# Thresholds, gate and second norm of a token tower: the same values with other operations, and a new order of stages

## The chip, the cores and the metric

One core of a Trainium2 chip runs the whole program. Its engines are PE (matrix products into eight PSUM banks, with PEld for its weight loads), DVE (vector work), ACT (functions and copies), POOL (here powers, and the DMAs with computed addresses) and SP (the other DMAs). The metric is the device time of one execution in microseconds, the median of several runs.

## What is computed

16 sequences of 128 tokens, width 128, float32. The reference, cut to what matters here:

```python
x   = layer_norm(emb[ids] + pos) * g1 + b1
a, g = split(conv1d(x, conv_w) + conv_b)           # three taps, two halves
h   = layer_norm(a * sigmoid(g) + x) * g2 + b2
n   = layernorm(h)
s_q = (n @ Wq.T >= 0.25); s_k = (n @ Wk.T >= 0.25); s_v = (n @ Wv.T >= 0.3)
h   = h + (causal & (s_q @ s_k.T > 0.1)) @ s_v
xf  = layernorm(h)
y   = sum over the two best of 16 experts of w_e * (gelu(xf @ W1[e] + b1[e]) @ W2[e] + b2[e])
out = h + xf + y
```

## The kernel before

The 16 sequences are four groups of four, so a stage of a group works on tiles of 128 x 512. The program has two parts. In the **front**, each group g goes through some 30 stages on four engines, in this order: the lookup of the first normed rows as two products (`lookup`, stage x0) and their sum on DVE (`make_x1`, x1); two halves of the convolution, six products each (`conv`, convg into bank 2 and conva into bank 3); the gate; the row centring of the sum (`centre_z`, zc, bank 4); mean squares on ACT (sq1), the power -1/2 on POOL (rs1), the scaling on DVE (zhat), the turn back to columns on PE (turnb, bank 0) and ACT's h0; the same again for the attention's norm (h0c, sq2, rs2); the projections of q and k (qk, banks 5 and 6), the thresholds (diag on DVE, thr on PE), the comparisons (spikeqk), v (bank 0 again) and its comparison (spikev), the score, the mask, the sum over v (attn), h1; the third norm (h1c, sq3, rs3, xf, copy); the router (logits), the choice of two experts (`choose` on DVE), the counting of places (`rank` on PE), the row addresses (`slots_of` on DVE, stage slot). Four stages scatter0 to scatter3 then issue on POOL two DMAs each (L414), which write 128 rows to their experts' places in DRAM: 8 DMAs a group, 32 in all.

In the **tile part**, 48 tiles of 128 rows are read back (xt), multiplied by their expert's weights on PE (L1031, L1044, L1054) and written to `parts`; a short last part sums and stores. SP waits for all 32 scatters before it reads the first tile. Between the parts PE runs 24 products that nobody reads (L1019), and ACT computes the exponentials for the experts' weights (L520) and loads Gelu's table.

What each engine does next in the front is fixed when the program is built: `front` sorts all stages of an engine by a start time from the table `STAGES` (one number per stage and group) and calls them in that order. An engine never passes a stage that waits. A stage waits on semaphores for its inputs, and for the bank or buffer that it overwrites.

The places that the change touches:

- **Gate** (ACT `gate_tanh` L475, `gate_a` L480; DVE `glu` L620). The sigmoid is written as a tanh: ACT makes tanh(g/2) from bank 2 and (a + bias)/2 from bank 3, and DVE makes (tanh + 1) times that. `cols_half` holds the halved biases. Tanh needs a function table, loaded once just ahead of the first one.
- **Second norm's sum** (PE `centre_z`, L902 and L903). The sum of gate output u and x1 is never formed: for each of four sequences PE adds two products into one place of bank 4, u with the centring matrix and x1 with the centring matrix. That is eight products a group; a float32 product runs as two passes, so the trace has 16.
- **Thresholds** (PE `threshold`, L938 and L939). q and k stay open sums in banks 5 and 6; the row scales on a diagonal, times a matrix of -0.25, are added to both, and DVE compares with 0 (`spikes_qk`, L641 and L643).
- **v** (PE `project_v`, L944) waits for ACT to have read bank 0 (`ms_ready[1]`).

```python
order = [(start, g, stage) for stage in program for g, start in enumerate(STAGES[stage])]
for _, g, stage in sorted(order):
    program[stage](g)
```

## Time and profile before

| | |
|---|---|
| median of 3 runs | 222.5 us (221.88 to 222.59) |
| the profiled execution, its own time | 224.36 us |
| its span, first to last instruction | 222.6 us |
| mean granted clock of PE | 0.832 of full speed |
| busy: PE, PEld, DVE, ACT, POOL | 165.8, 116.3, 84.8, 77.9, 103.0 us |
| instructions: PE, DVE, ACT, POOL | 888, 270, 299, 138 |
| the chain that ended last | PE 63%, POOL 10%, issue 9%, DVE 8%, DMA 6%, ACT 2% |

The profiled execution took 1.9 us more than the median of the runs; 1.76 us of its time lie outside the span. No engine is busy all the time: PE is the busiest with 74%. The front ends at about 135 us, the tiles run from 138 to 196 us, the rest is the last writes and sums. Shares of the whole span say little about a change in the front; the rows below are read stage by stage. In the chain, "issue" is time in which the engine waited for nothing that the profile shows. PEclk is the granted clock as a share of 2.4 GHz; 0.50 is 1.2 GHz.

### The profile page before, as it was taken

What the parts mean: (1) busy time and instruction counts of PE and PEld (TensorE: products, weight loads), DVE (VectorE), ACT (ScalarE), POOL (GpSimd) and SP (SyncE); (2) the same over time, 40 slices, a digit from 0 to 9 for tenths busy, and PEclk for the clock granted to TensorE, in tenths of its full rate; (3) what the DMA queues carried; (4) which work ended last, traced back from release to release, by engine and by line L of the source; (5) the groups of instructions that cost most, each with busy time, mean ns of one, the idle gap of its engine ahead of it and who ended that gap; (6) DMA issues with size and microseconds to landing.
All of it is one profiled execution on the core that took longest, in us unless ns stands there. A gap on an engine that the chain in (4) does not pass through costs nothing.

```text
span 222.6 us, 3532 instructions
## 1 busy us (share of the span) xinstructions
PE 165.8 (74%) x888; PEld 116.3 (52%) x888; DVE 84.8 (38%) x270; ACT 77.9 (35%) x299; POOL 103.0 (46%) x138
## 2 busy tenths in 40 slices
PE   5967689999999968868649900999999999960000
PEld 3423346484566655554536300887787799950000
DVE  2173021221616363284679520134344423220085
ACT  2100412322233442153330300365665578740150
POOL 7000002004031246767777771077777777777070
PEclk9996955969999995999555875599999999996555
DMA  3499700000000001101114511234344432100496
GB/s 69 99 347 295 273 3 0 0 0 1 0 0 3 0 1 35 39 15 36 49 36 146 161 50 49 59 104 116 101 111 123 113 107 64 30 17 12 139 240 188
DMA packets 23779, 18.00 MB, mean 81 GB/s; under 512 B 4093, under 2 KB 21571, under 8 KB 23632
## 3 DMA queue, kind: packets, MB, share of 16 engines
q1 hardware_dynamic: 20048, 12.96, 21.5%
q0 software_dynamic: 2560, 4.27, 5.8%
q10 hardware_dynamic: 1152, 0.54, 0.9%
q8 instruction: 8, 0.13, 0.3%
q14 instruction: 11, 0.09, 0.1%
HBM read 11.30 MB, written 7.51 MB: 84 GB/s over the span
## 4 chain that ended last, share of the span: by engine, by line
PE 63%; POOL 10%; issue 9%; DVE 8%; DMA 6%; ACT 2%; SPq 1%; DVEq 0%; POOLq 0%
PE bank L1054 12%; PE bank L884 11%; PE bank L1044 10%; POOL slots L414 6%; PE bank L919 5%; POOL parts L428 3%; PE bank L902 3%; PE bank L1031 3%; PE bank L876 2%; PE bank L903 2%; DMA work_a<-parts 2%; PE bank L877 2%; PE bank L932 2%; PE bank L933 2%; DVE work_c L802 2%
## 5 line engine op out<-in xcount | busy, mean ns | idle before, releaser
L428 POOL DMA_INDIRECT parts<-work_a,xt x48 | 47.3, 985 | 24.3 <-DVE work_a L785 17.3
L414 POOL DMA_INDIRECT slots<-stage,slot_of x32 | 32.6, 1019 | 10.6 <-issue 8.7
L536 ACT ACTIVATE act_hT<-bank,tile_b 128x128 f32<-128x128 f32 x96 | 30.1, 364 | 20.1 <-PE bank L1044 20.1
L405 POOL TENSOR_SCALAR meansq_e<-meansq 128x4 f32<-128x4 f32 x12 | 2.8, 233 | 70.6 <-ACT squares L488 70.6
L1054 PE MATMUL bank<-w_sb,act_hT 128*128 (+1 forms) x192 | 32.5, 292 | 1.4 <-issue 0.3
L1054 PEld LDWEIGHTS bank<-w_sb,act_hT 128*128 128x128 f32 x192 | 25.5, 193 | 7.6 <-issue 7.2
L785 DVE TENSOR_TENSOR work_a<-bank,fb_bc 128x128 f32<-128x128 f32 x48 | 14.0, 292 | 36.7 <-PE bank L1054 36.7
L884 PE MATMUL bank<-x1T,convw_sb 128*128 128x512 f32 x48 | 24.4, 658 | 1.2 <-DVE x1T L613 1.2
L488 ACT ACTIVATE squares<-bank 128x128 bf16<-128x128 f32 x48 | 12.6, 285 | 29.6 <-PE bank L903 15.3
L1031 PE MATMUL bank<-ident,xt 128*128 128x128 f32 x48 | 13.8, 288 | 11.3 <-DMA xt<-slots 11.3
L1044 PE MATMUL bank<-xtT,tile_w 128*128 128x128 f32 x128 | 21.1, 291 | 0.3 <-issue 0.3
L1044 PEld LDWEIGHTS bank<-xtT,tile_w 128*128 128x128 f32 x128 | 18.1, 205 | 0.7 <-issue 0.7
L526 ACT ACTIVATE xtT<-bank 128x128 f32<-128x128 f32 x48 | 13.3, 278 | 11.9 <-PE bank L1031 11.9
L884 PEld LDWEIGHTS bank<-x1T,convw_sb 128*128 128x128 f32 x48 | 10.0, 216 | 12.7 <-issue 12.7
L780 DVE COPY tile_w<-w_sb 128x256 f32 x32 | 10.4, 325 | 12.2 <-PE bank L1044 9.9
L1031 PEld LDWEIGHTS bank<-ident,xt 128*128 128x128 f32 x48 | 7.2, 150 | 12.1 <-DMA xt<-slots 12.1
L488 ACT ACTIVATION_READ_ACCUMULATOR squares<-bank 128x1 f32 x48 | 10.3, 215 | 0.0
L1044 PE MATMUL bank<-xtT,w_sb 128*128 128x128 f32 x64 | 9.8, 275 | 0.0
L876 PE MATMUL bank<-onehot,emb_g 16*128 16x512 f32 x8 | 5.4, 756 | 4.8 <-issue 3.1
L919 PE MATMUL bank<-centre,h1T 128*128 128x128 f32 x32 | 6.5, 364 | 3.2 <-DVE h1T L664 3.2
L406 POOL TENSOR_TENSOR scale_of<-meansq_e,minus_half 128x4 f32<-128x4 f32 x8 | 8.3, 1041 | 0.7
L902 PEld LDWEIGHTS bank<-centre,work_a 128*128 128x128 f32 x32 | 6.8, 258 | 3.2 <-issue 3.2
(184 smaller groups left out, 256.6 us busy)
## 6 DMA issues: line engine op xcount, KB each, us to landing
xt<-slots SPq DMA_DIRECT2D x48, 66.0 KB, 1.9
w_sb<-in_L_ffn_W_dram SPq DMA_DIRECT2D x1, 2048.0 KB, 9.9
fb_bc<-in_L_ffn_b_dram SPq DMA_DIRECT2D x1, 1024.0 KB, 6.2
work_b<-parts SPq DMA_DIRECT2D x4, 256.0 KB, 3.7
work_a<-parts SPq DMA_DIRECT2D x4, 256.0 KB, 5.3
out_dram<-work_c SPq DMA_DIRECT2D x4, 256.0 KB, 2.4
parts<-work_a,xt POOLq DMA_INDIRECT x48, 2.3
slots<-zero_rows SPq DMA_DIRECT2D x9, 66.0 KB, 6.0
```

What stands on the lines that cost most here:

```text
L414: pool.indirect_dma_start(out=slots, out_offset=bass.IndirectOffsetOnAxis(ap=slot_of[:, g, k, s:s + 1].bitcast(U32), axis=0), in_=stage[:, ...
L428: pool.indirect_dma_start(out=parts, out_offset=bass.IndirectOffsetOnAxis(ap=xt[:, u, ROW_PLACE:ROW_PLACE + 1].bitcast(U32), axis=0), in_= ...
L488: last = act.activation(blocks(squares[:, which, g, :], s), blocks(src, s), ACT.Square, scale=P ** -0.5, accum_out=meansq[:, which, g, s:s ...
L526: act.activation(xtT[:, j % HB, :], bank[j % XB][:, 0:P], ACT.Copy).then_inc(t_xT, 1)
L536: last = act.activation(act_hT[:, b, c, :], bank[2 + b][:, c * P:(c + 1) * P], ACT.Gelu, bias=tile_b1[:, c, j:j + 1])
L785: dve.tensor_tensor(y_sb[:, u, :], bank[5 + b][:, 0:D], flat(fb2_bc[:, expert_of(j), :]), ALU.add).then_inc(t_y, 1)
L884: last = pe.matmul(by_seq(bank[3 - half][:]), convw_sb[:, w, half * D:(half + 1) * D], x1T[:, g, :, w:w + L], start=(w == 0), stop=(w == T ...
L902: pe.matmul(blocks(bank[4], s), blocks(work["u"][:, g, :], s), centre[:], start=True, stop=False)
L919: last = pe.matmul(blocks(dst, s), blocks(rows[:, g, :], s), centre[:], start=True, stop=True)
L1031: pe.transpose(bank[j % XB][:, 0:P], xt[:, u, 0:D], ident[:]).then_inc(t_xT_psum, 1)
L1044: last = pe.matmul(bank[2 + b][:, c * P:(c + 1) * P], w1[:, c * P:(c + 1) * P], xtT[:, b, :], start=True, stop=True)
L1054: last = pe.matmul(bank[5 + j % 2][:, 0:D], act_hT[:, b, c, :], flat(w2_sb[:, expert_of(j), c, :]), start=(c == 0), stop=(c == 1))
```

## The change

Four things change, all in the front.

- The gate is ACT's Sigmoid, one activation a group, and DVE reads the other half from bank 3 and adds its bias: (a + bias) * gate in one instruction. ACT's second activation and the halved biases go. The lookup of the next group, which overwrites bank 3, now waits for DVE's result u.
- DVE adds u and x1 into `z`, and PE centres z by four products a group in place of eight.
- One threshold product a group, of the scales and a matrix of 0.25, goes to bank 0; ACT copies it to SBUF (`evacuate_thresholds`); DVE compares banks 5 and 6 with the copy. q and k are closed sums. v, which overwrites bank 0, waits for that copy.
- `STAGES` is another table, so each engine's order is another one.

```diff
-        STAGES = dict(onehot=(9.2, 9.9, 10.7, 13.0), x0=(10.1, 17.2, 24.2, 31.5), x1=(11.4, 18.4, 25.3, 33.5),
+        STAGES = dict(onehot=(13.8, 15.2, 14.5, 16.0), x0=(14.7, 27.1, 41.2, 58.0), x1=(16.9, 29.3, 43.3, 60.2),
...
-                act.activation(work["tanh"][:, g, :], bank[2][:], ACT.Tanh, scale=0.5,
-                               bias=cols_half[:, 1:2]).then_inc(tanh_ready, 1)
-
-            def gate_a(g):
-                act.wait_ge(conva_psum, g + 1)
-                act.activation(work["a"][:, g, :], bank[3][:], ACT.Identity, scale=0.5,
-                               bias=cols_half[:, 0:1]).then_inc(a_ready, 1)
+                act.activation(work["gate"][:, g, :], bank[2][:], ACT.Sigmoid, bias=cols[:, CG]).then_inc(gate_ready, 1)
...
+            def evacuate_thresholds(g):
+                act.wait_ge(th_psum, g + 1)
+                act.activation(work["threshold"][:, g, :], bank[0][:], ACT.Copy).then_inc(th_ready, 1)
...
-                dve.wait_ge(tanh_ready, g + 1)
-                dve.wait_ge(a_ready, g + 1)
-                dve.scalar_tensor_tensor(out=work["u"][:, g, :], in0=work["tanh"][:, g, :], scalar=1.0,
-                                         in1=work["a"][:, g, :], op0=ALU.add, op1=ALU.mult).then_inc(u_ready, 1)
+                dve.wait_ge(gate_ready, g + 1)
+                dve.wait_ge(conva_psum, g + 1)
+                dve.scalar_tensor_tensor(out=work["u"][:, g, :], in0=bank[3][:], scalar=cols[:, CA],
+                                         in1=work["gate"][:, g, :], op0=ALU.add, op1=ALU.mult).then_inc(u_ready, 1)
+                dve.wait_ge(u_ready, g + 1)
+                dve.tensor_tensor(by_seq(work["z"][:, g, :]), by_seq(work["u"][:, g, :]), x1T[:, g, :, PAD:],
+                                  ALU.add).then_inc(z_ready, 1)
...
-                dve.wait_ge(qk_psum, 2 * g + 1)
-                dve.tensor_scalar(spike_q[:, g, :], bank[5][:], 0.0, None, ALU.is_ge)
                 dve.wait_ge(qk_psum, 2 * g + 2)
-                dve.tensor_scalar(spike_k[:, g, :], bank[6][:], 0.0, None, ALU.is_ge).then_inc(spikes_ready, 1)
+                dve.tensor_tensor(spike_q[:, g, :], bank[5][:], work["threshold"][:, g, :], ALU.is_ge)
+                dve.tensor_tensor(spike_k[:, g, :], bank[6][:], work["threshold"][:, g, :],
+                                  ALU.is_ge).then_inc(spikes_ready, 1)
...
-                for s in range(GS):
-                    pe.matmul(blocks(bank[4], s), blocks(work["u"][:, g, :], s), centre[:], start=True, stop=False)
-                    last = pe.matmul(blocks(bank[4], s), x1T[:, g, s, PAD:], centre[:], start=False, stop=True)
-                last.then_inc(zc_psum, 1)
+                centre_rows(bank[4], work["z"], g).then_inc(zc_psum, 1)
...
-                pe.matmul(bank[5][:], minus_th[:], work["diag"][:, g, :], start=False, stop=True).then_inc(qk_psum, 1)
-                pe.matmul(bank[6][:], minus_th[:], work["diag"][:, g, :], start=False, stop=True).then_inc(qk_psum, 1)
+                pe.matmul(bank[0][:], th_all[:], work["diag"][:, g, :], start=True, stop=True).then_inc(th_psum, 1)
...
-                pe.wait_ge(ms_ready[1], g + 1)
+
+                pe.wait_ge(th_ready, g + 1)
```

**The new order on PE, at the start.** Before, from the first convolution to the first centring of z (L884 is the convolution, L863 and L865 prepare the attention's and the router's weights, L876 and L877 are the lookup of group 1, L902 and L903 the centring of group 0):

```order
L884 MATMUL bank<-x1T,convw_sb 128x512 x6
L863 MATMUL bank<-wqkvT,centre 128x384
L865 MATMUL bank<-wr_sb,centre 128x16
L876 MATMUL bank<-onehot,emb_g 128x512
L877 MATMUL bank<-onehot,ones_f 128x512
L902 MATMUL bank<-centre,work_a 128x128
L903 MATMUL bank<-centre,x1T 128x128
```

Now the same place (L875 and L876 are the lookup, L862 and L864 the weights, L883 the convolution, L895 the centring):

```order
L854 MATMUL bank<-ident,wqkv 128x128 x3
L875 MATMUL bank<-onehot,emb_g 128x512
L876 MATMUL bank<-onehot,ones_f 128x512
L862 MATMUL bank<-wqkvT,centre 128x384
L864 MATMUL bank<-wr_sb,centre 128x16
L883 MATMUL bank<-x1T,convw_sb 128x512 x6
L895 MATMUL bank<-centre,work_d 128x128 x4
L875 MATMUL bank<-onehot,emb_g 128x512
L876 MATMUL bank<-onehot,ones_f 128x512
```

The weights' products have moved ahead of the first convolution, and the lookup of group 1 behind the centring of group 0.

**The new order on PE, ahead of the first row addresses.** Before, the last products ahead of rank of group 0 (L919 centres h0 of group 2, L951 is the score of group 1, L944 is v of group 2, the rows from L983 on are rank of group 0):

```order
L919 MATMUL bank<-centre,h0T 128x128 x4
L951 MATMUL bank<-spike_q,spike_k 128x128 x4
L944 MATMUL bank<-wqkvTc,h0T 128x128 x4
L983 MATMUL bank<-region_b,ones_row_b 128x64
L985 MATMUL bank<-chosen_b,before_b 128x64
L988 MATMUL bank<-chosen_b,ones_b 128x48
```

Now (L940 is v of group 1, L915 turns group 2 back, L947 is the score of group 1, L979 and L981 begin rank of group 0; L895 is h0 of group 2, L956 attn of group 1, L895 with work_d z of group 3):

```order
L940 MATMUL bank<-wqkvTc,h0T 128x128 x4
L883 MATMUL bank<-x1T,convw_sb 128x512 x3
L915 MATMUL bank<-ident,work_b 128x128 x4
L947 MATMUL bank<-spike_q,spike_k 128x128 x4
L979 MATMUL bank<-region_b,ones_row_b 128x64
L981 MATMUL bank<-chosen_b,before_b 128x64
L984 MATMUL bank<-chosen_b,ones_b 128x48
L984 MATMUL bank<-chosen_b,ones_b 128x32
L984 MATMUL bank<-chosen_b,ones_b 128x16
L987 MATMUL bank<-chosen_sum,ones_b 128x64
L895 MATMUL bank<-centre,h0T 128x128 x4
L956 MATMUL bank<-routed,spike_v 128x128 x4
```

Centring of z of group 3, centring of h0 of group 2 and v of group 2, which stood ahead of rank of group 0, now stand behind it. All other products that stood ahead of it still do.

**The new order on POOL.** Before, from the first scatters on (two rows L405 and L406 are one power, L414 the scatters; ahead of these rows stand eight powers):

```order
L414 DMA slots<-stage,slot_of 34944x132 x4
L405 TENSOR_SCALAR meansq_e<-meansq 128x4
L406 TENSOR_TENSOR scale_of<-meansq_e,minus_half 128x4
L414 DMA slots<-stage,slot_of 34944x132 x2
L405 TENSOR_SCALAR meansq_e<-meansq 128x4
L406 TENSOR_TENSOR scale_of<-meansq_e,plus_half 128x4
L414 DMA slots<-stage,slot_of 34944x132 x4
L405 TENSOR_SCALAR meansq_e<-meansq 128x4
L406 TENSOR_TENSOR scale_of<-meansq_e,minus_half 128x4
L414 DMA slots<-stage,slot_of 34944x132 x4
```

Behind them stand the last power and 18 scatters. Now, from the third scatter on (ahead stand two scatters of group 0, the power rs2 of group 2 and the power rs1 of group 3):

```order
L412 DMA slots<-stage,slot_of 34944x132 x2
L403 TENSOR_SCALAR meansq_e<-meansq 128x4
L404 TENSOR_TENSOR scale_of<-meansq_e,minus_half 128x4
L412 DMA slots<-stage,slot_of 34944x132 x6
L403 TENSOR_SCALAR meansq_e<-meansq 128x4
L404 TENSOR_TENSOR scale_of<-meansq_e,plus_half 128x4
L403 TENSOR_SCALAR meansq_e<-meansq 128x4
L404 TENSOR_TENSOR scale_of<-meansq_e,minus_half 128x4
L412 DMA slots<-stage,slot_of 34944x132 x10
L403 TENSOR_SCALAR meansq_e<-meansq 128x4
L404 TENSOR_TENSOR scale_of<-meansq_e,minus_half 128x4
L412 DMA slots<-stage,slot_of 34944x132 x12
```

Four powers stood behind the first scatter, and now six do. Behind the last power (rs3 of group 3) stood 18 scatters, and now 12 do.

## Rows read from the trace of the kernel before

**Rows 1.** The chain that ended last: start us, us, what.

```profile
133.90 2.29 DMA slots<-stage,slot_of
...
140.04 1.20 PE bank L1044 x4
```

**Rows 2.** POOL in order of time: start us, us, engine, line, [idle before].

```profile
84.47 1.36 POOL L414 DMA_INDIRECT slots<-stage,slot_of  x1 [1.12 <-DVE slot_of L706]
...
88.66 0.96 POOL L414 DMA_INDIRECT slots<-stage,slot_of  x1 [0.30 <-issue]
...
92.62 0.96 POOL L414 DMA_INDIRECT slots<-stage,slot_of  x1 [0.30 <-issue]
96.06 0.23 POOL L405 TENSOR_SCALAR meansq_e<-meansq 128x4 f32<-128x4 f32 x1 [2.48 <-ACT squares L488]
...
101.02 0.96 POOL L414 DMA_INDIRECT slots<-stage,slot_of  x1 [0.75 <-DVE slot_of L706]
...
110.06 0.23 POOL L405 TENSOR_SCALAR meansq_e<-meansq 128x4 f32<-128x4 f32 x1 [0.32 <-ACT squares L488]
...
132.63 0.96 POOL L414 DMA_INDIRECT slots<-stage,slot_of  x1 [0.31 <-issue]
133.90 0.96 POOL L414 DMA_INDIRECT slots<-stage,slot_of  x1 [0.30 <-issue]
```

**Rows 3.** All engines in order of time, 78 to 84 us.

```profile
80.63 1.16 PE L944 MATMUL bank<-wqkvTc,h0T 128*128 128x128 f32 x8 [1.01 <-ACT squares L488]
...
81.72 0.20 PE L983 MATMUL bank<-region_b,ones_row_b 1*128 1x64 bf16 x1
...
83.36 0.17 DVE L706 CAST slot_of<-slot_f 128x8 int32<-128x8 f32 x1
```

**Rows 4.** Stretches: busy us (instructions) by engine, then PE's granted clock.

```profile
32.32:35.89 3.57, 3.57 (x17) 3.57 (x17) 1.44 (x2) 0.00 (x0) 0.00 (x0) 0.50 0.00 0
45.18:48.69 3.51, 3.51 (x17) 3.51 (x17) 1.44 (x2) 0.00 (x0) 0.00 (x0) 0.51 0.00 0
59.84:61.56 1.72, 1.72 (x7) 0.76 (x5) 1.69 (x3) 0.78 (x1) 0.00 (x0) 1.00 0.00 0
76.55:78.34 1.79, 1.79 (x18) 1.78 (x16) 1.55 (x10) 0.30 (x2) 0.00 (x0) 1.00 0.02 5
78.34:79.23 0.89, 0.89 (x10) 0.88 (x9) 0.82 (x9) 0.00 (x0) 0.00 (x0) 1.00 0.00 0
79.45:81.72 2.27, 1.26 (x12) 0.97 (x9) 1.03 (x3) 2.27 (x17) 0.97 (x2) 1.00 0.00 0
```

**Rows 5.** PE in order of time, 14 to 31 us.

```profile
15.54 1.02 PE L877 MATMUL bank<-onehot,ones_f 16*128 16x512 f32 x2
...
18.22 6.94 PE L884 MATMUL bank<-x1T,convw_sb 128*128 128x512 f32 x12 [1.18 <-DVE x1T L613]
25.00 0.81 PE L863 MATMUL bank<-wqkvT,centre 128*128 128x384 f32 x2
...
28.64 2.04 PE L876 MATMUL bank<-onehot,emb_g 16*128 16x512 f32 x2 [2.70 <-issue]
```

**Rows 6.** Groups by line and shape, 15 to 95 us: busy us, mean ns.

```profile
L613 DVE SCALAR_TENSOR_TENSOR x1T<-bank,cols,work_c 128x512 f32<-128x512 f32 x4 | 3.0, 750 | 0.1
...
L480 ACT ACTIVATE work_d<-bank,cols_half 128x512 f32<-128x512 f32 x4 | 2.7, 687 | 12.0 <-PE bank L884 12.0
...
L635 DVE TENSOR_TENSOR work_d<-ident,scale_of 128x512 f32<-128x512 f32 x3 | 2.0, 681 | 0.0
```

**Rows 7.** All engines in order of time, 125 to 130 us.

```profile
126.09 1.28 ACT L522 ACT_TABLE_LOAD   x1
...
128.95 0.29 DVE L780 COPY tile_w<-w_sb 128x256 f32 x1 [0.92 <-issue]
```

**Rows 8.** The stretches view, between PE's last warm-up product and the tiles.

```profile
130.57:138.21 7.64, 0.00 (x1) 0.01 (x1) 0.48 (x2) 0.00 (x0) 3.37 (x4) 0.50 0.14 44
138.21:144.23 6.02, 5.14 (x21) 4.35 (x22) 0.79 (x3) 2.14 (x8) 0.00 (x0) 0.50 0.23 59
```

More of the change, by code:

```diff
@@ L87, in tower_kernel @@
         ones_f = sb("ones_f", [P, P])
-        minus_th = sb("minus_th", [P, P])
+        th_all = sb("th_all", [P, P])
         one_root = sb("one_root", [1, 1])
@@ new lines, in tower_kernel @@
+        STAGES = dict(onehot=(13.8, 15.2, 14.5, 16.0), x0=(14.7, 27.1, 41.2, 58.0), x1=(16.9, 29.3, 43.3, 60.2),
+                      convg=(18.6, 34.3, 48.9, 62.8), conva=(21.4, 31.0, 45.1, 66.6),
+                      gate=(21.6, 37.3, 51.8, 66.4), glu=(24.3, 38.3, 53.5, 69.5), zc=(26.0, 40.1, 55.2, 72.6),
+                      sq1=(27.3, 41.4, 57.4, 74.5), rs1=(29.6, 43.6, 59.7, 77.1), zhat=(31.3, 45.4, 61.7, 78.8),
+                      turnb=(33.8, 51.6, 69.3, 82.9), h0=(34.5, 52.7, 70.1, 84.7), h0c=(37.1, 54.1, 71.1, 85.7),
+                      sq2=(38.4, 55.4, 72.4, 87.0), rs2=(40.6, 57.6, 75.5, 91.6), qk=(38.2, 60.0, 73.7, 88.9),
+                      diag=(42.4, 59.4, 77.3, 93.4), thr=(43.3, 61.8, 78.2, 94.3), th=(44.5, 63.0, 79.5, 96.7),
+                      v=(47.8, 65.5, 80.5, 97.7), spikeqk=(46.1, 66.9, 80.5, 98.3),
+                      spikev=(49.1, 68.3, 81.9, 99.8), score=(52.2, 69.9, 82.1, 100.0),
+                      mask=(52.8, 71.1, 82.7, 101.4), attn=(53.7, 72.2, 83.6, 102.4),
+                      h1=(55.0, 72.8, 86.8, 102.9), h1c=(56.3, 76.1, 87.8, 103.9),
+                      logits=(57.4, 75.6, 90.7, 105.0), sq3=(59.5, 77.4, 89.1, 105.2),
+                      rs3=(61.7, 81.2, 93.2, 107.5), choose=(63.5, 83.4, 94.9, 109.2),
+                      xf=(63.8, 82.9, 94.9, 109.2), copy=(65.6, 85.5, 97.5, 111.1),
+                      rank=(70.3, 87.0, 98.8, 112.8), slot=(71.8, 87.9, 100.5, 113.7),
+                      scatter0=(78.6, 99.8, 111.6, 122.5), scatter1=(82.7, 94.7, 102.4, 117.4),
+                      scatter2=(85.3, 89.1, 104.9, 114.9), scatter3=(73.0, 97.3, 109.0, 120.0),
+                      weights=(13.0, 13.1, 13.2, 13.3), weightsc=(16.5, 16.51, 16.52, 16.53))
@@ L285, in flat @@
             return ap.rearrange("p o n -> p (o n)")
-        work = dict(pos=work_c, tanh=work_c, a=work_d, u=work_a, zhat=work_b, diag=work_d)
+        work = dict(pos=work_c, gate=work_c, u=work_a, z=work_d, zhat=work_b, diag=work_d, threshold=work_c)
         def zero_fill(eng, e):
@@ L453, in _ @@
             act.activation(root[:, 1, :], root[:, 0, :], ACT.Sqrt).then_inc(root_ready, 1)
-            act.activation(cols_half[:], cols[:, CA.start:CG.stop], ACT.Copy, scale=0.5).then_inc(cols_half_ready, 1)
-            act.wait_ge(cols_half_ready, 1)
             def weights(g):
@@ L470, in weights_c, with gate @@
                                    ACT.Copy).then_inc(qkvTc_ready, 1)
[L472 removed]
+            def gate(g):
                 act.wait_ge(convg_psum, g + 1)
[L475 to L481 removed]
+                act.activation(work["gate"][:, g, :], bank[2][:], ACT.Sigmoid, bias=cols[:, CG]).then_inc(gate_ready, 1)
             def mean_squares(which, full, src):
@@ L508, in copy_rows @@
                 act.activation(stage[:, 1, g, :, 0:D], stage[:, 0, g, :, 0:D], ACT.Copy).then_inc(staged, 1)
-            front(weights=weights, weightsc=weights_c, tanh=gate_tanh, a=gate_a,
+            front(weights=weights, weightsc=weights_c, gate=gate,
                   sq1=mean_squares(0, zc_psum, bank[4]), h0=evacuate_h0, sq2=mean_squares(1, h0c_psum, bank[0]),
-                  sq3=mean_squares(2, h1c_psum, bank[1]), xf=norm_h1, copy=copy_rows)
+                  th=evacuate_thresholds, sq3=mean_squares(2, h1c_psum, bank[1]), xf=norm_h1, copy=copy_rows)
             act.wait_ge(count_ready, 1)
@@ L892, in conv_a, with centre_rows @@
                 conv(0, g, conva_psum)
+            def centre_rows(dst, rows, g):
+                for s in range(GS):
+                    last = pe.matmul(blocks(dst, s), blocks(rows[:, g, :], s), centre[:], start=True, stop=True)
+                return last
             def centre_z(g):
-                pe.wait_ge(u_ready, g + 1)
+                pe.wait_ge(z_ready, g + 1)
                 if g == 0:
@@ L915, in turn_back @@
                 last.then_inc(zT_psum, 1)
-            def centre_rows(dst, rows, g):
-                for s in range(GS):
-                    last = pe.matmul(blocks(dst, s), blocks(rows[:, g, :], s), centre[:], start=True, stop=True)
-                return last
             def centre_h0(g):
```

37 lines of the change are left out of this document (9 added, 28 removed).

## Prediction

> **What bounds the kernel now.** I read the chain that ended last first. It runs mostly over PE while the front's groups are computed, and over POOL at the end: the last scatter is issued at 133.90, its DMA lands 2.29 us later, and the first experts' products start at 140.04 [rows 1]. So the front ends when POOL has issued its 32nd scatter; what PE does late in the front is beside it. Next I read POOL in order of time [rows 2]. From the first scatter at 84.47 to the end of the last at 134.86 (133.90 + 0.96) are 50.39 us. A scatter follows the one before after 1.27 us (133.90 - 132.63), so 32 of them are some 40 us: most of this stretch is POOL's own rate. The rest is four powers between scatters and three waits, of 2.48, 0.75 and 0.32 us; 0.30 of the middle one is the usual gap, so 3.25 us are lost. Two things can move the end: when the first scatter starts, and what stands between the scatters.
>
> What releases the first scatter? The row addresses of group 0 are ready at 83.53 (83.36 + 0.17) [rows 3]. They need rank of group 0, which PE starts at 81.72, right behind v of another group. PE waits ahead of that v for 1.01 us and is otherwise packed; group 0 waits here for work of groups 1 to 3 that stands ahead of it on PE. So I make a ledger of PE's work ahead of rank of group 0.
>
> **The change on PE, ahead of rank of group 0.** Centring of z: group 0 took 3.57 us and group 1 3.51 at a granted clock of 0.50, group 3 1.79 at full clock [rows 4]; group 2 ran at full clock too and I give it the same 1.79. Half the products stay in groups 0 to 2, and group 3's now stand behind rank. At the clock they ran at that is 1.79 + 1.76 + 0.89 + 1.79 = 6.2 us less, at full clock 0.89 x 3 + 1.79 = 4.5. Thresholds: both products of a group took 1.72 [rows 4]; one of two in groups 0 and 1 gives 2 x 0.86 = 1.7. Centring of h0 of group 2, 0.89, moves behind rank, and so does v of group 2 with its wait, 2.27 [rows 4]. The weights' products, 25.00 to 25.94 (28.64 less the wait of 2.70), move ahead of the first convolution, into PE's wait of 1.18 there [rows 5]: 0.9. Together 10.3 us at full clock, 12.0 as they ran.
>
> Against this stand waits of PE. Before, it waited 2.70 us for the first tanh with its table load [rows 5]; now the load runs under the convolution, and PE goes straight to the centring, which needs two DVE steps after the last half of the convolution. The same pattern, a step from a bank and a sum, is x1: from PE's lookup (15.54 + 1.02 = 16.56) to the convolution at 18.22 took 1.66 [rows 5]. So centring starts at 18.22 + 6.94 + 1.66 = 26.82, 1.82 after 25.00. The lookup of group 1 then stands behind it, so x1 of group 1, which lay beside the centring before, is waited for: 1.66. x1 of group 2 has one threshold product (0.86) beside it: 0.8 left. Waits: 1.82 + 1.66 + 0.80 - 2.70 = 1.6 us more. Rank of group 0 comes 8.7 us earlier with the products at full price, 10.5 as they ran.
>
> **The clock.** The row first: the same centring costs 3.57 at 0.50 and 1.79 at 1.00 [rows 4], and which products fall into a stretch at half clock is not fixed by their place. I take full price, 8.7, since taking products out of such a stretch moves others into it. The Trainium skill, "TensorE: Matmul & The Clock Gate", Part 1 (the clock gate), says that PE's clock is held down by default and that activity releases it; this speaks against a change that takes products from PE and leaves waits. The trace agrees so far: granted 0.50 while PE stood idle from 130.57 to 138.21, and for the first 6.02 us of the tiles [rows 8]. By that rule the sum would come out at the first rival's time.
>
> **The change on POOL.** The first scatter at 84.47 - 8.7 = 75.8. A power between scatters costs 1.43: from 88.66 to 92.62 are 3.96 with one power, two plain steps are 2.53 [rows 2]. There are two more of them behind the first scatter: +2.9. The three waits go, -3.25: the queue starts earlier, and what comes behind the first scatters (the norms of groups 2 and 3) is asked for later in the queue than it is made. Last scatter done at 75.8 + 50.4 + 2.9 - 3.2 = 125.8, 9.1 earlier.
>
> **What else.** DVE gets one sum a group, both operands in SBUF, 0.68 by the diagonal's row; the gate product now reads a bank and a column, 0.75 at most by the x1 row [rows 6]; the comparisons keep their shape. That is 0.75 x 4 = 3 us on an engine that is 38% busy, and the 1.43 per group that lies on the path is in the 1.66 above. ACT loses one activation of 0.69 and gains a copy of the same shape: nothing [rows 6]. The path from diagonal to comparison gets longer by the copy less one product, and v, whose wait is now for the copy, keeps PE behind it waiting where the copy is late; before rank of group 0 half a convolution stands between, which covers it. ACT needs one more table load ahead of the exponentials, 1.28 by Gelu's load; DVE's first copy of expert weights, at 128.95, hangs behind it [rows 7]. The last power of POOL starts at 110.06 and all 18 scatters behind it end 24.80 later [rows 2]; with 12 that is 17.2, so it starts at 108.6, 1.5 earlier. The copy comes at 128.95 - 1.5 + 1.28 = 128.7, the products that need it at 140.04 - 9.1 = 130.9: covered by 2.2.
>
> The tiles: PE's warm-up products end 1.5 earlier, the tiles start 9.1 earlier, so PE idles some 3 us between and no longer 10.7. The 5.14 us that PE was busy at half clock there [rows 8] could shrink by up to 2.6; at the other end nothing changes. I take 0.3, near the lower end, as tile reads and ACT's steps stand between those products.
>
> **Sum.** -9.1 - 0.3 = -9.4 us. The profiled execution, 224.36 us (span 222.6, 1.76 around it), would be 215.0. Its time is 1.86 above the median of the runs, 222.5; from the median the change gives **213.1 us**.
>
> **Rivals.**
> *Half clock.* PE's new waits cost one more stretch at half clock ahead of rank. Priced by the stretch of 6.02 [rows 8], PE does half its work there: 3.0 us later, 216.1. For it: four waits where PE had one long and few short ones. Against: the first convolution already runs partly at half clock, and the work that remains is packed.
> *POOL's waits come back.* The powers rs2 of group 2 and rs1 of group 3 now stand right behind two scatters; PE centres h0 of group 2 only behind rank of group 0. If POOL waits as long as before, +3.25: 216.4. The 0.94 us from the addresses (83.53) to the first scatter and two steps of 1.27 give 3.5 us for the centring (0.89) and the squares behind it, hence I think it is just covered.
> *No change.* The first scatter is not held by PE but by DVE's choice or the third norm of group 0: then it stays at 84.47, and only the queue's sum counts, -0.4: 222.1. The ledger speaks against it: in the new order the third norm's products and the choice stand well ahead of rank.
> *Slower: the round trip over bank 0.* Threshold product, ACT's copy, v, its comparison and the next group's turn back all use bank 0 in turn. If in each of three rounds the copy (0.69) and half a convolution on PE in front of v (6.94 / 2 = 3.47 [rows 5]) come on top, the last power starts 12.5 later, at 122.6, and the last scatter ends 17.2 later at 139.8: 4.9 later, 227.4. It decides from 117.7 on (134.86 - 17.2). Against it: the ledger has the half convolution ahead of v as work that PE must do anyway.
>
> **How the numbers follow.** Forecast, with more or less of the ledger: 0.74; half clock 0.10; POOL's waits 0.08; no change 0.03; slower 0.05. The forecast's own range: 10.5 for 8.7 in the ledger and 2.6 for 0.3 at the tiles give 213.1 - 1.8 - 2.3 = 209.0 at the low end. At the high end the range takes in either of the two middle rivals and some of the other: 217.5. What lies above, and both at once, is below 0.2. A measurement of this kernel tells 0.3% (0.7 us) from no change. Faster: 0.74 + 0.10 + 0.08 = 0.92; within 0.3%: 0.03; slower: 0.05.
>
> **What would show it.** Right: the first scatter at about 76 us and POOL without waits to the last one, done at about 126; centring of z in eight passes of some 0.9 us at full clock; a wait of some 1.7 us ahead of the first centring and ahead of the second convolution; a table load of 1.28 ahead of the exponentials with no wait behind it; tile steps as before. Wrong: PE waiting for the copy ahead of v, a first scatter later than 80, idle time on POOL between scatters, or tiles that wait for their weights.

## The result, and the profile after

The changed kernel takes **213.2 us** (median of four: 211.24, 211.19, 215.16, 216.27); the kernel before, beside it, 222.55. The ratio is 0.950, 95% interval 0.947 to 0.953; it is formed from the two executions at 211.2, because the two others were counted as disturbed. Forecast were 213.1 and a range from 209.0 to 217.5. The profiled execution took 211.24 us (span 209.5), 13.1 less than that of before; the sum had 9.4. The median fits better than the working does: that it comes within 0.1 us of the forecast is luck, as the four executions lie in two pairs, at 211.2 and at 215 to 216.

POOL in order of time, changed kernel (start us, us, engine, line, [idle before]), to be set beside [rows 2]:

```profile
71.31 1.23 POOL L412 DMA_INDIRECT slots<-stage,slot_of  x1 [11.82 <-DVE slot_of L705]
72.85 0.96 POOL L412 DMA_INDIRECT slots<-stage,slot_of  x1 [0.31 <-issue]
73.84 0.24 POOL L403 TENSOR_SCALAR meansq_e<-meansq 128x4 f32<-128x4 f32 x1
...
86.77 0.96 POOL L412 DMA_INDIRECT slots<-stage,slot_of  x1 [0.91 <-DVE slot_of L705]
...
104.71 0.24 POOL L403 TENSOR_SCALAR meansq_e<-meansq 128x4 f32<-128x4 f32 x1
105.03 1.04 POOL L404 TENSOR_TENSOR scale_of<-meansq_e,minus_half 128x4 f32<-128x4 f32 x1
...
120.59 0.96 POOL L412 DMA_INDIRECT slots<-stage,slot_of  x1 [0.30 <-issue]
```

The first scatter starts at 71.31 (before 84.47), the last ends at 121.55 (before 134.86). The stretch between is 50.24 us (before 50.39): two more powers, and of the three waits one of 0.91 is left. So nearly all of the gain was made ahead of the first scatter. PE there, in order of time, to be set beside [rows 3] and [rows 5]:

```profile
17.59 6.46 PE L883 MATMUL bank<-x1T,convw_sb 128*128 128x512 f32 x12 [0.29 <-DVE x1T L607]
...
25.69 1.16 PE L895 MATMUL bank<-centre,work_d 128*128 128x128 f32 x8 [1.64 <-DVE work_d L618]
...
30.33 4.36 PE L883 MATMUL bank<-x1T,convw_sb 128*128 128x512 f32 x6 [1.57 <-DVE x1T L607]
...
44.68 0.70 PE L883 MATMUL bank<-x1T,convw_sb 128*128 128x512 f32 x1 [0.52 <-DVE x1T L607]
...
68.06 0.20 PE L979 MATMUL bank<-region_b,ones_row_b 1*128 1x64 bf16 x1
```

The waits are those of the ledger: 1.64 ahead of the first centring (1.66 forecast), 1.57 and 0.52 ahead of the convolutions (1.66 and 0.80). The centring has eight passes. Yet rank of group 0 starts at 68.06, 13.7 earlier than before, where the ledger had 8.7. The difference shows in the granted clock. Stretches of the kernel before (the stretch and its length in us; busy us (instructions) of PE, PEld, DVE, ACT, POOL; PE's granted clock; DMA share; GB/s):

```profile
17.94:21.35 3.41, 3.13 (x4) 1.51 (x5) 0.78 (x2) 0.00 (x0) 0.00 (x0) 0.50 1.06 292
...
28.18:38.42 10.24, 9.78 (x23) 5.75 (x24) 2.13 (x3) 1.50 (x9) 0.89 (x2) 0.50 0.01 2
...
45.24:48.65 3.41, 3.41 (x17) 3.41 (x17) 1.44 (x2) 0.00 (x0) 0.00 (x0) 0.50 0.00 0
48.65:81.72 33.07, 32.06 (x163) 20.58 (x161) 13.43 (x35) 13.13 (x67) 7.28 (x12) 1.00 0.00 1
```

And of the changed kernel:

```profile
16.33:19.74 3.41, 3.12 (x7) 1.71 (x6) 1.08 (x2) 1.85 (x3) 0.00 (x0) 0.50 1.06 296
...
29.98:33.39 3.41, 3.06 (x4) 1.51 (x5) 0.89 (x2) 0.00 (x0) 0.00 (x0) 0.50 0.02 5
33.39:68.06 34.67, 33.21 (x142) 18.79 (x140) 16.12 (x39) 12.07 (x53) 6.58 (x10) 1.00 0.00 0
```

Ahead of rank PE was granted half clock (1.2 GHz) for 17.1 us before and for 6.8 us after. PE was busy for nine tenths and more of these stretches, and work at half clock takes twice as long [rows 4], so 10.3 us less of it are worth 5.1: 8.7 + 5.1 = 13.8. Whether the change or chance took that stretch away was the first question for the runs. The second: what part is due to the operations, what to the order? The third: the chain that ended last now goes through the added table load, which the forecast had called covered.

The end of the chain that ended last, changed kernel (start us, us, what):

```profile
119.55 1.28 ACT L514
120.85 0.42 ACT exps L514
121.48 0.43 DVE w_work L758
123.24 0.55 DVEq L276
126.85 1.19 PE bank L1040 x4
```

### The profile page after: what moved, and what is told of

Read it like the earlier page. It is cut to its first block, busy times and chain, and to the rows that moved or that the text cites. A ratio compares the mean times of both kernels' runs of the same rounds, so it can differ in the third digit from the quotient of the medians.

```text
span 209.5 us, 3459 instructions
## 1 busy us (share of the span) xinstructions
PE 156.6 (75%) x848; PEld 110.0 (53%) x848; DVE 88.8 (42%) x274; ACT 78.8 (38%) x299; POOL 103.2 (49%) x138
## 4 chain that ended last, share of the span: by engine, by line
PE 53%; DVE 14%; POOL 13%; issue 7%; DMA 4%; ACTq 4%; ACT 2%; DVEq 1%; SPq 1%; POOLq 0%
PE bank L1050 13%; PE bank L883 11%; PE bank L1040 11%; POOL slots L412 6%; PE bank L895 4%; POOL parts L426 3%; POOL scale_of L404 3%; PE bank L1027 3%; DMA work_a<-parts 2%; PE bank L875 2%; ACTq L289 2%; DVE work_c L801 2%; ACTq L290 2%; PE bank L876 2%; DVE x1T L607 1%
## 5 line engine op out<-in xcount | busy, mean ns | idle before, releaser
L412 POOL DMA_INDIRECT slots<-stage,slot_of x32 | 31.8, 993 | 21.4 <-DVE slot_of L705 13.3
L1050 PEld LDWEIGHTS bank<-w_sb,act_hT 128*128 128x128 f32 x192 | 26.0, 196 | 7.0 <-issue 6.6
L883 PE MATMUL bank<-x1T,convw_sb 128*128 128x512 f32 x48 | 24.6, 657 | 2.4 <-DVE x1T L607 2.4
L883 PEld LDWEIGHTS bank<-x1T,convw_sb 128*128 128x128 f32 x48 | 9.8, 215 | 14.2 <-issue 10.4
L1027 PE MATMUL bank<-ident,xt 128*128 128x128 f32 x48 | 13.8, 287 | 3.7 <-DMA xt<-slots 3.7
L779 DVE COPY tile_w<-w_sb 128x256 f32 x32 | 12.2, 381 | 3.7 <-issue 2.3
L615 DVE SCALAR_TENSOR_TENSOR work_a<-bank,cols,work_c 128x512 f32<-128x512 f32 x4 | 3.0, 748 | 16.3 <-PE bank L883 8.7
L404 POOL TENSOR_TENSOR scale_of<-meansq_e,minus_half 128x4 f32<-128x4 f32 x8 | 9.2, 1145 | 0.7
L496 ACT ACTIVATE stage<-bank,scale_of 128x128 f32<-128x128 f32 x16 | 4.6, 370 | 11.3 <-POOL scale_of L404 11.3
L541 ACT ACTIVATE work_c<-work_b,w_top 128x128 f32<-128x128 f32 x12 | 3.8, 391 | 12.7 <-DMA work_b<-parts 12.7
```

The lines of the kernel that those rows point to most:

```text
L404: pool.tensor_tensor(scale_of[:, which, g, :], meansq_e[:, which, g, :], exponent[:], ALU.pow).then_inc(scale_ready[which], 1)
L412: pool.indirect_dma_start(out=slots, out_offset=bass.IndirectOffsetOnAxis(ap=slot_of[:, g, k, s:s + 1].bitcast(U32), axis=0), in_=stage[:, ...
L779: dve.tensor_copy(tile_w1[:, j % WB, :], flat(w1_sb[:, expert_of(j), :])).then_inc(t_w1, 1)
L883: last = pe.matmul(by_seq(bank[3 - half][:]), convw_sb[:, w, half * D:(half + 1) * D], x1T[:, g, :, w:w + L], start=(w == 0), stop=(w == T ...
L1027: pe.transpose(bank[j % XB][:, 0:P], xt[:, u, 0:D], ident[:]).then_inc(t_xT_psum, 1)
L1050: last = pe.matmul(bank[5 + j % 2][:, 0:D], act_hT[:, b, c, :], flat(w2_sb[:, expert_of(j), c, :]), start=(c == 0), stop=(c == 1))
```

## The experiments

Twelve kernels ran. Each trace is read by one measure: the start of rank of group 0, less half of the half-clock time ahead of it (the sum of the stretches granted 0.50). It says where rank would start at full clock. Last in a row is the spread of all executions of a kernel (4 to 6 each; of before the 47 beside these runs, median 222.3).

| kernel | half clock ahead | rank of group 0 | measure | last scatter ends | its time | all executions |
|---|---|---|---|---|---|---|
| before | 17.1 | 81.72 | 73.2 | 134.86 | 224.36 | 219.2 to 225.1 |
| changed | 6.8 | 68.06 | 64.6 | 121.55 | 211.24 | 211.2 to 216.3 |
| changed, again | 17.1 | 73.65 | 65.1 | 126.59 | 216.66 | 210.8 to 216.7 |
| exponentials first | 17.1 | 72.68 | 64.1 | 125.62 | 217.13 | 212.0 to 217.7 |
| filled waits | 13.7 | 71.25 | 64.4 | 124.79 | 215.48 | 210.2 to 215.5 |
| two centrings | 10.2 | 71.30 | 66.2 | 124.12 | 215.07 | 213.0 to 215.1 |
| old thresholds | 17.1 | 74.18 | 65.6 | 127.49 | 216.83 | 212.0 to 216.8 |
| old gate | 17.1 | 74.17 | 65.6 | 128.96 | 218.54 | 214.6 to 218.8 |
| old operations, new order | 10.2 | 72.67 | 67.6 | 125.47 | 215.94 | 215.9 to 219.1 |
| z alone, old order | 17.1 | 76.89 | 68.4 | 128.96 | 218.54 | 218.3 to 218.6 |
| z and gate, old order | 20.5 | 83.51 | 73.3 | 135.86 | 225.78 | 224.8 to 225.8 |
| late powers | 6.8 | 67.65 | 64.2 | 115.40 | 205.41 | 204.8 to 210.9 |
| late powers, 36 warm-ups | 17.1 | 72.78 | 64.2 | 119.74 | 210.37 | 205.0 to 211.3 |
| late powers, 48 warm-ups | 10.2 | 69.97 | 64.8 | 117.97 | 208.15 | 204.9 to 210.5 |

**The changed kernel again**, unaltered.

> The changed kernel itself, unaltered, for a second trace and its spread. Theory (ledger and clock): rank of group 0 came 13.7 us earlier in the profiled execution (81.72 to 68.06) where the ledger had 8.7; the other 5 are the clock's: ahead of rank PE was granted half clock for 17.1 us before and for 6.8 us after, and half of those 10.3 us is 5.1. If so, where half clock falls differs from execution to execution: rank of group 0 lies at 64.7 plus half of the half-clock time ahead of it, so anywhere from 66 to 73, and the executions spread over 4 to 5 us as the four known ones do (211.2 to 216.3). Rival (the ledger missed a wait that the new order removes): rank of group 0 comes at 68.1 within 0.5 whatever the clock did, and the runs lie within 0.7 us of 211.2.

Measured: ratio 0.954 (0.949 to 0.960). The second trace has 17.1 us at half clock ahead of rank, as before had:

```profile
18.08:21.49 3.41, 3.28 (x4) 1.51 (x5) 0.00 (x0) 1.33 (x2) 0.00 (x0) 0.50 1.06 291
...
28.32:38.56 10.24, 8.67 (x12) 3.04 (x11) 2.04 (x3) 0.89 (x8) 1.28 (x2) 0.50 0.01 2
...
48.80:52.21 3.41, 3.41 (x5) 1.35 (x5) 1.51 (x3) 0.00 (x0) 0.00 (x0) 0.50 0.00 0
```

Rank starts at 73.65, 5.6 later than in the first trace with the same instructions, and the time is 5.4 longer. At equal half clock the change brings rank 81.72 - 73.65 = 8.1 us earlier; the ledger's 8.7 holds, and the other 5 were the clock's in that execution. Over all ten executions of the changed kernel the median is 214.3.

**Old operations in the new order**: before's gate, centring, thresholds and comparison under the new table, with `th` left out and starts for the second activation that I chose (only the entries that differ are shown).

```diff
-                      gate=(21.6, 37.3, 51.8, 66.4),
+                      tanh=(21.6, 37.3, 51.8, 66.4), a=(23.9, 33.9, 47.9, 69.2),
```

> Before's four operations (tanh gate with two activations, eight centring products, two threshold products, comparison with 0) in the new order of stages. Theory (the ledger adds up): three centrings and two thresholds ahead of rank of group 0 are back, 3 x 0.89 + 2 x 0.86 = 4.4 us at full clock; rank of group 0 at 72.5 if the clock does as in the changed kernel's trace, the time 4.4 above the changed kernel, about 217, between both kernels. Rival (the order alone brings it): as the changed kernel, 211 to 213. Rival (the operations alone bring it): as before, 222.5.

Measured: 0.976 (0.970 to 0.983). The measure is 67.6: of some 8.6 us the order alone brings 5.6, and the operations, within it, the other 3 (4.4 by the ledger). The time lies between both kernels, and both rivals fell.

**z and the new gate in the old order**, thresholds as before (against before; only the entries that differ are shown).

```diff
-                      tanh=(16.2, 23.2, 30.5, 38.7), a=(14.8, 21.8, 29.1, 37.7), glu=(17.2, 24.2, 32.7, 39.9),
+                      gate=(16.2, 23.2, 30.5, 38.7), glu=(17.2, 24.2, 32.7, 39.9),
```

> The new gate and the new sum z with four centring products, in before's order and with before's thresholds. Theory (the ledger adds up): four centrings ahead of rank of group 0 are halved, 4 x 0.89 = 3.6 us less at full clock, up to 6.2 if they fall into half clock; nothing else moves ahead of rank; 222.5 - 3.6 = 218.9 (216.3 at the low end). Rival (the order alone brings it): 222.5. Rival (the operations alone bring it): 213, as the changed kernel.

Measured: 1.014 (1.009 to 1.018), slower than before, and the measure is 73.3, as before: the four halved centrings show no gain. A theory fell here: the ledger does not add up part by part. PE ahead of the three lookups:

```profile
30.73 1.88 PE L867 MATMUL bank<-onehot,emb_g 16*128 16x512 f32 x2 [3.53 <-DVE work_a L608]
...
43.89 1.09 PE L867 MATMUL bank<-onehot,emb_g 16*128 16x512 f32 x2 [1.22 <-DVE work_a L608]
...
57.72 1.56 PE L867 MATMUL bank<-onehot,emb_g 16*128 16x512 f32 x2 [2.13 <-DVE work_a L608]
```

In the old order a lookup stands right behind the convolution whose bank 3 it overwrites. With the new gate it waits for DVE's product there, behind the sigmoid, and no longer for ACT's copy of that half.

**z alone in the old order** tests that.

```diff
+                dve.wait_ge(u_ready, g + 1)
+                dve.tensor_tensor(by_seq(work["z"][:, g, :]), by_seq(work["u"][:, g, :]), x1T[:, g, :, PAD:],
+                                  ALU.add).then_inc(z_ready, 1)
...
-                for s in range(GS):
-                    pe.matmul(blocks(bank[4], s), blocks(work["u"][:, g, :], s), centre[:], start=True, stop=False)
-                    last = pe.matmul(blocks(bank[4], s), x1T[:, g, s, PAD:], centre[:], start=False, stop=True)
-                last.then_inc(zc_psum, 1)
+                centre_rows(bank[4], work["z"], g).then_inc(zc_psum, 1)
```

> Before with one change: DVE's sum z and four centring products a group; gate, thresholds and order as before. The measure is the start of rank of group 0 less half of the half-clock time ahead of it: 73.2 before, 73.3 with new gate and z in the old order. Theory (what ate the centring's saving there is the gate's read of bank 3, since the next lookup then waits for DVE's u: 3.53, 1.22 and 2.13 us ahead of three lookups where before had 2.70, 0.39 and none): the lookups' waits are as before, the measure is 73.2 - 3.6 = 69.6, the time about 219. Rival (DVE's extra sum ahead of each centring eats it): 73, with waits of PE ahead of the centrings.

Measured: 0.984 (0.981 to 0.987), 3.3 us. The lookups' waits are again those of before, PE in order of time:

```profile
28.82 1.45 PE L879 MATMUL bank<-onehot,emb_g 16*128 16x512 f32 x2 [2.70 <-issue]
...
41.15 1.09 PE L879 MATMUL bank<-onehot,emb_g 16*128 16x512 f32 x2 [0.39 <-issue]
...
54.40 1.12 PE L879 MATMUL bank<-onehot,emb_g 16*128 16x512 f32 x2
```

The measure is 68.4, 4.8 less than before (3.6 expected, why it is 1.2 more stays open; the half-clock time is the same 17.1). So the gate alone costs 4.9 in the old order (73.3 - 68.4), 3.8 of it in these waits (6.88 against 3.09). All four operations together were not run in the old order.

**Single operations undone in the new order.** First the sum z (PE centres u and x1 as before), then the thresholds (two products into banks 5 and 6, no copy), then the gate. Of each only lines on PE are shown; the steps on ACT and DVE change with them:

```diff
-                pe.wait_ge(z_ready, g + 1)
+                pe.wait_ge(u_ready, g + 1)
...
-                pe.matmul(bank[0][:], th_all[:], work["diag"][:, g, :], start=True, stop=True).then_inc(th_psum, 1)
+                pe.matmul(bank[5][:], minus_th[:], work["diag"][:, g, :], start=False, stop=True).then_inc(qk_psum, 1)
+                pe.matmul(bank[6][:], minus_th[:], work["diag"][:, g, :], start=False, stop=True).then_inc(qk_psum, 1)
...
-                    pe.wait_ge(u_ready, g)
+                    pe.wait_ge(a_ready, g)
```

> The changed kernel with before's eight centring products and no z on DVE. The measure is the start of rank of group 0 less half of the half-clock time ahead of it: 64.6 and 65.1 in two traces of the changed kernel, 73.2 before. Theory (the ledger): four more products in each of groups 0 to 2, 3 x 0.89 = 2.7 more, and the wait for z (0.69) gone in group 0: 66.7. Rival (what DVE's sum costs eats what the products save): 64.6 to 65.1.

> The changed kernel with before's two threshold products into banks 5 and 6, no copy on ACT, v without its wait for the copy. By the same measure (64.6 to 65.1): theory (the ledger): two more products of 0.86 ahead of rank: 66.5. Rival (the round trip over bank 0 costs what the product saves): 64.6 to 65.1, and PE's waits ahead of v (0.69 in the changed kernel) gone behind rank with no later scatter.

> The changed kernel with before's gate: tanh and a second activation on ACT, z kept. By the same measure the changed kernel has 64.6 and 65.1. Theory (in the new order each lookup stands behind the centring, which waits for z anyway, so the gate's read of bank 3 holds nobody): 64.1 to 65.6, the time as the changed kernel's. It also needs no table load ahead of the exponentials, which the ledger has as covered: from the last scatter to the first experts' product 5.2 to 5.4 us as now. Rival (the new gate is worth a step of 0.7 a group on PE's path): 66 or more. Rival (that table load holds the tiles): 1 us less from the last scatter to the tiles.

Measured: two centrings 0.960 (0.954 to 0.967), measure 66.2; old thresholds 0.958 (0.949 to 0.966), 65.6; old gate 65.6, its times 214.6 to 218.8 without an interval. Six traces with the changed kernel's front up to rank have 64.1 to 65.1, so the measure carries about 0.5. Ahead of rank the sum z is worth 1.1 to 2.1, as the ledger has it (2.7 less 0.7). The thresholds' 0.5 to 1.5 is at the low end of 1.7 and not told apart from its rival. The gate has the same 65.6, at the upper edge of its theory and short of its rival's 66. PE's wait ahead of the first centring, 1.64 in the changed kernel, shows one step of it. PE, old gate:

```profile
27.60 1.20 PE L902 MATMUL bank<-centre,work_a 128*128 128x128 f32 x8 [2.31 <-DVE work_a L625]
```

So ahead of rank the new gate saves a step of 0.7 once, and not once a group.

What counts in the end is the first scatter, 3.25 us behind rank of group 0 in both traces of the changed kernel. In between, DVE makes group 3's product and z and another group's mask, then the row addresses. DVE, changed kernel:

```profile
68.36 0.69 DVE L618 TENSOR_TENSOR work_d<-work_a,x1T 128x512 f32<-128x512 f32 x1
...
69.57 0.28 DVE L700 TENSOR_TENSOR rank_of<-chosen,bank 128x128 f32<-128x128 f32 x1
```

Without z on DVE (two centrings) it is 2.53 us; with the old gate, whose product waits for ACT's second activation, 3.91. Corrected for half clock as rank is, the first scatter lies at 68.7 with two centrings, at 68.9 with the old thresholds and at 69.6 with the old gate, against 67.4 to 68.4 in the six traces. Counted there, z is worth 0.3 to 1.3, the thresholds 0.5 to 1.5 and the gate 1.2 to 2.2: the gate is worth more, and z less, than rank shows. The last scatter of the old gate ends another 1.2 us later (a stretch of 50.88, against 49.69 in the changed kernel's second trace, with a wait of 1.57 for row addresses); PE was granted less clock there (0.72 from rank on, against 0.77), so this is not put down to the gate.

The old gate needs no table load ahead of the exponentials, and from the last scatter's end to the first experts' product it takes 5.22 us, 5.30 and 5.35 in the changed kernel. So the rival that this load holds the tiles (1 us less) fell.

**Exponentials first**, ahead of ACT's zero-row DMAs.

```diff
+            act.wait_ge(shifted_ready, 1)
+            act.activation(exps[:], shifted[:], ACT.Exp)
+            act.activation(top_exps[:], top_shifted[:], ACT.Exp).then_inc(exp_ready, 1)
+            act.activation(gelu_of_one[:], ones_row[:, 0:1], ACT.Gelu)
             act.wait_ge(count_ready, 1)
```

> The changed kernel with ACT's exponentials, and the table loads in front of them, ahead of its eight zero-row DMAs, so that the expert weights' copies on DVE come some 4 us earlier. Theory (the table load is covered): the copy is done at 124.56 and the products that need it start at 126.85, so they wait for something else: from the end of the last scatter to the first experts' product stay 5.3 us, the time is the changed kernel's within 0.3%. Rival (the chain that ended last runs through that load, 1.28, and DVE's copies): the products start 1 to 2 us earlier after the last scatter, and the time falls by as much.

Measured: the products do not come earlier, and the time shows no gain: the six executions have a median of 217.0 us, where the ten of the changed kernel have 214.3, and both spread over some 6 us. From the end of the last scatter to the first experts' product it takes 6.06 us, and 5.30 and 5.35 in the changed kernel. All engines, in order of time, exponentials first:

```profile
121.76 6.91 ACTq L290 DMA_DIRECT2D slots<-zero_rows  x7
...
124.89 0.29 DVE L780 COPY tile_w<-w_sb 128x256 f32 x1 [1.07 <-issue]
...
129.74 0.48 PE L1028 MATMUL bank<-ident,xt 128*128 128x128 f32 x1 [3.71 <-DMA xt<-slots]
...
130.91 0.47 PE L1028 MATMUL bank<-ident,xt 128*128 128x128 f32 x1 [0.69 <-DMA xt<-slots]
131.41 0.28 ACT L521 ACTIVATE xtT<-bank 128x128 f32<-128x128 f32 x1 [0.88 <-PE bank L1028]
...
131.68 1.20 PE L1041 MATMUL bank<-xtT,tile_w 128*128 128x128 f32 x4 [0.30 <-ACT xtT L521]
```

The first copy is done 6.5 us ahead of the product (125.18 to 131.68), which starts behind the second tile's turn and so behind its read. So the table load is covered, as old gate has shown too; the chain view had gone back over a releaser that was long done. Of the 0.7 us more, 0.2 to 0.3 lie between the first read's issue and PE (2.20 us, 1.91 in the second trace). Now ACT's zero-row DMAs run into these reads; whether they cause it was not tried.

**Filled waits.**

```diff
             def conv_a(g):
+                if 1 <= g <= 2:
+                    fill((5, 1)[g - 1], 1)
                 conv(0, g, conva_psum)
```

(and 4 products ahead of the first lookup, 5 ahead of the first centring)

> The changed kernel with products that nobody reads in PE's waits ahead of the first lookup (4), the first centring (5), the convolution of group 1 (5) and of group 2 (1). Theory (the clock falls after PE's waits, and that is what spreads the runs): the half-clock time ahead of rank of group 0, 6.8 and 17.1 us in two traces, falls to 3.4 or less, rank comes at 65 to 66.5, and the executions lie at 208 to 211 with little spread. Rival (half clock falls where it will, whatever PE does in those waits): half-clock time ahead of rank still between 6.8 and 17.1, runs between 211 and 217, and up to 1 us more where the filling products themselves run at half clock.

Measured: 0.952 (0.946 to 0.958). The theory fell. Stretches of that kernel:

```profile
16.81:23.63 6.82, 6.32 (x10) 2.86 (x9) 0.81 (x2) 2.18 (x4) 0.00 (x0) 0.50 1.07 297
...
30.46:33.87 3.41, 3.41 (x8) 1.26 (x8) 2.04 (x3) 0.00 (x0) 1.04 (x1) 0.50 0.02 5
61.14:64.55 3.41, 3.41 (x6) 1.33 (x5) 3.23 (x19) 0.00 (x0) 0.00 (x0) 0.50 0.01 2
```

PE's idle time from the first lookup to rank fell from 5.0 and 5.4 us in the changed kernel to 2.3, yet PE was still granted 0.50 for 13.7 us ahead of rank, and the executions spread nearly as widely, from 210.2 to 215.5. The stretch at 61.14 began where PE had worked without a wait since 54.09, in order of time:

```profile
54.09 0.38 PE L963 MATMUL bank<-routed,spike_v 128*128 128x128 bf16 x4 [0.94 <-DVE routed L656]
...
61.03 1.79 PE L936 MATMUL bank<-h0T,wqkvTc 128*128 128x512 f32 x2
```

Not every wait was filled, but this stretch had none just ahead of it.

**Late powers.** The six powers behind the first scatter leave POOL: ACT takes the square root (one more table load, 1.28 us), DVE the reciprocal for two of the three norms.

```diff
+        LATE = ((1, 2), (0, 3), (2, 1), (1, 3), (2, 2), (2, 3))
...
+                    if which == 1:
+                        act.activation(scale_of[:, which, g, :], meansq[:, which, g, :], ACT.Sqrt,
+                                       bias=eps_col[:]).then_inc(scale_ready[which], 1)
...
+                    dve.reciprocal(scale_of[:, which, g, :],
+                                   meansq_e[:, which, g, :]).then_inc(scale_ready[which], 1)
```

> The changed kernel with the six powers that stand behind the first scatter taken off POOL: ACT makes the square root, DVE the reciprocal where one is needed, so POOL issues scatters only. Theory (POOL's queue sets the front's end): the stretch from the first scatter to the end of the last, 50.24 us in the changed kernel, loses six powers of 1.4, 8.4 us, less what group 3's addresses (ready at 109.87, 38.6 behind the first scatter, 8 scatters or 10.2 us ahead of the end) then hold back: 42 to 45 us, and the time some 6 us below the changed kernel at the same clock. Rival (PE and ACT hold group 3 back anyway): the stretch shrinks by less than 2 us and POOL gets waits of several us ahead of its last eight scatters.

Measured: 206.2 us in the median, ratio 0.923 (0.916 to 0.930): **it beats both kernels**. POOL, in order of time:

```profile
70.90 1.23 POOL L418 DMA_INDIRECT slots<-stage,slot_of  x1 [11.82 <-DVE slot_of L724]
...
85.14 0.96 POOL L418 DMA_INDIRECT slots<-stage,slot_of  x1 [3.71 <-DVE slot_of L724]
...
114.45 0.95 POOL L418 DMA_INDIRECT slots<-stage,slot_of  x1 [0.30 <-issue]
```

From the first scatter to the end of the last are 44.50 us in place of 50.24. Six powers of 1.4 are 8.4; POOL gets a wait of 3.71 for group 1's addresses, where the theory had group 3's. With the same half clock ahead of rank as the first trace (6.8) the time is 5.8 us less. So POOL's queue sets the front's end.

**More warm-up products** (WARM 36, then 48 in place of 24) in that version.

> The version with the late powers on ACT and DVE, with 36 warm-up products in place of 24. There PE stood idle for 4.79 us ahead of the first tile, and the first 4.4 us of the tiles ran at half clock (granted 0.50 from 118.2 to 125.1). Theory (the idle time ahead of the tiles brings that stretch): 12 more products of 0.22 leave some 2 us idle, the tiles start at full clock, and the time falls by 1 to 2 us. Rival (PE's clock falls there anyway, or the first tiles are held by their reads and not by PE): no change; if the added products run at half clock, 0.45 each, the tiles start up to 0.5 us later.

> The version with the late powers on ACT and DVE, with 48 warm-up products. With 24 and with 36 PE stood idle for 4.79 and 4.29 us ahead of the first tile, and from the first experts' product to the eighth group of four took 5.84 us both times, mostly at half clock; that product started 5.27 and 5.29 us behind the last scatter. Theory (the idle time brings the half clock at the tiles' start): the idle time is 2 us or less, the eighth group starts 3.6 to 4.5 us behind the first, and the time is 1 to 2 us below that of 24 products, whose runs were 204.8 to 210.9. Rival (the clock falls there whatever PE did just before): 5.8 us again, time as with 24. Price, if products run at half clock (0.45 each): the first experts' product comes up to 1 us later.

Measured: ratios 0.930 (0.924 to 0.937) and 0.928 (0.917 to 0.938); neither is told apart from 24. With 36 PE still idled for 4.29 us, since here the scatters ended later: nothing follows. With 48, stretches between the last warm-up product and the eighth group of experts' products:

```profile
119.68:121.45 1.77, 0.01 (x1) 0.00 (x0) 0.68 (x3) 0.00 (x0) 0.00 (x0) 1.00 0.18 38
121.45:124.20 2.75, 1.45 (x7) 0.86 (x7) 0.13 (x1) 0.73 (x3) 0.00 (x0) 1.00 0.32 70
124.20:127.60 3.40, 3.26 (x14) 3.12 (x15) 0.66 (x3) 1.41 (x6) 0.14 (x1) 0.50 0.29 66
```

PE idles for 1.77 us, and the first tile starts at full clock; half clock then comes 2.75 us later and for a shorter time. The eighth group still starts 5.83 us behind the first. PE is busy for 1.45 of the first 2.75 us, so full clock there hardly helps; why the clock then fell stays open.

## Why the prediction was right

- **The bound.** Right: POOL's scatters set the end of the front. Late powers shows it, with its two variants: only there did POOL's stretch fall to 43.7 to 44.7 us (49.3 to 50.9 in all others), and the end with it. PE's clock hardly touches it: from rank to the last scatter's end the mean granted clock was 0.74 before and 0.68 and 0.77 after, and the stretch 50.39, 50.24 and 49.69.
- **The ledger, 8.7 us.** Right at equal clock: 8.1 in rank's start, 8.1 to 9.1 by the measure. Its parts are not free to choose, which the working did not say: z alone brings 3.3 us in the old order, and the gate with it takes more than that back. The step that I wrote as "the lookup of group 1 then stands behind it" cost 1.66 us in my sum; it is what makes the new gate harmless: in the changed kernel the lookups at 26.78, 41.13 and 56.67 wait for nothing.
- **First scatter at 75.8.** 71.31 with little half clock, 76.90 with the half clock of before. In both traces 3.25 us lie between rank and the first scatter, 2.75 before: DVE's product and sum of group 3, which the ledger left out here, stand ahead of the row addresses. The first scatter moved with rank, so "no change" fell.
- **POOL, 50.0 us** (50.4 + 2.9 - 3.2). 50.24 and 49.69. Of the waits, 0.91 is left in the first trace and none in the second; that rival fell.
- **Half clock.** The weak step was "I take full price, 8.7, since taking products out of such a stretch moves others into it". At equal half clock the price was right, but the working took the half clock itself as the same from execution to execution. The changed kernel had 6.8 and 17.1 us of it ahead of rank, so a profiled execution can lie 5 us off the price, and the working gave the clock one rival, on the slow side. That rival drew on the Trainium skill, "TensorE: Matmul & The Clock Gate", Part 1: less activity, a lower clock. In the front the runs do not bear it out: the changed kernel, with less work on PE and as much idle time between the first lookup and rank (5.0 and 5.4 us, 5.3 before), had 6.8 and 17.1 us at half clock against 17.1, and filling waits did not take it away. [rows 4] had a sign of it: 0.50 there with PE busy for all of 3.57 us.
- **The table load, covered by 2.2.** The copy ends at 124.56 (124.27 + 0.29), the products start at 126.85: 2.29. All engines in order of time, to [rows 7]:

```profile
119.55 1.28 ACT L514 ACT_TABLE_LOAD   x1 [11.64 <-issue]
...
124.27 0.29 DVE L779 COPY tile_w<-w_sb 128x256 f32 x1 [0.92 <-issue]
```

- **The tiles, 0.3 earlier.** This term was wrong, though small. PE idled for 3.00 us ahead of the tiles, as forecast, but they took no less: from the first experts' product to the span's end are 82.56 us before (222.6 - 140.04), 82.65 and 82.86 after. Their first 6.34 us ran at a granted 0.56:

```profile
126.85:133.19 6.34, 6.34 (x32) 6.17 (x33) 1.28 (x5) 2.77 (x12) 1.27 (x2) 0.56 0.28 72
```

- **Slower by bank 0's round trip.** Fell: the copy is 0.60, and PE's wait for it ahead of v, 0.69, lies behind rank.

With equal half clock ahead of rank (17.1) the two traces differ by 224.36 - 216.66 = 7.7 us, the medians of all executions by about 8, where the sum had 9.4: 0.6 less in the ledger, 0.5 between rank and the first scatter, 0.6 at the tiles, and 0.3 around them (5.35 in place of 5.18 ahead, 1.86 in place of 1.76 outside the span); against this POOL's stretch came out 0.3 shorter than the forecast 50.0.

## What to carry to other kernels

Compare two traces of a kernel with a changing clock only after counting the half-clock time ahead of the point compared; a gain of 13 us in one pair of traces was 8 by all others. When a step reads a bank directly in place of a copy, look at who overwrites the bank next: the same gate made rank of group 0 4.9 us later in one order and no later in the other. When one engine's queue sets the end, move its small other work away first; six powers off POOL gave 5.8 us, where the whole change gave 8.
